# Reciprocals spread by GpSimd and a DMA transpose; value products behind the next scores; shifted maximum at once

**Profiler page.** How to read it: one execution, slowest core, us unless ns; L and a number is a source line. 1 busy time by engine, 2 the same in 40 slices (tenths; PEclk the granted TensorE clock), 3 DMA queues, 4 the chain that set the end, 5 groups by cost and what they waited for, 6 DMA issues and landing times. The chain is left out here.

```text
span 2008.0 us, 43654 instructions
## 1 busy us (share of the span) xinstructions
PE 1937.3 (96%) x13682; PEld 1069.4 (53%) x13682; DVE 1411.2 (70%) x2467; ACT 1161.9 (58%) x2007; POOL 667.0 (33%) x726
## 2 busy tenths in 40 slices
PE   7999988999999999999999998999999999999999
PEld 5444435666666666666666665444444444444444
DVE  5765638898988989898988986755556464546542
ACT  4333328888888888889888885532323232323321
POOL 1010005666666666666666664000000000000000
PEclk9999999999999999999999999899999999999999
DMA  6786769888887888888877885634435253434110
GB/s 224 201 223 193 219 186 251 192 201 187 204 186 191 198 190 195 190 203 186 201 189 193 194 191 127 218 120 155 136 133 171 98 193 113 144 126 149 66 42 21
DMA packets 528972, 341.49 MB, mean 170 GB/s; under 512 B 415824, under 2 KB 465104, under 8 KB 528848
## 3 DMA queue, kind: packets, MB, share of 16 engines
q1 hardware_dynamic: 510016, 295.45, 57.7%
q0 software_dynamic: 18896, 45.19, 7.2%
HBM read 216.20 MB, written 42.47 MB: 129 GB/s over the span
## 5 line engine op out<-in xcount | busy, mean ns | idle before, releaser
L955 DVE CUSTOM_DVE_ANT_0 biased<-ps_attend,skew 128x1024 f32<-128x1024 f32 x512 | 624.2, 1220 | 101.3 <-PE ps_attend L1067 89.9
L1084 PE MATMUL ps_attend<-ident,probs 128*128 128x128 f32 x3072 | 430.0, 277 | 29.6 <-ACT probs_T L1019 27.6
L1006 ACT ACTIVATE probs<-biased,neg_max 128x1024 f32<-128x1024 f32 x384 | 442.7, 1157 | 14.6 <-DVE neg_max L955 13.2
L1084 PEld LDWEIGHTS ps_attend<-ident,probs 128*128 128x128 f32 x3072 | 351.3, 141 | 154.8 <-ACT probs_T L1019 83.0
L1294 ACT ACTIVATE hidden<-ps_feed,b1T 128x512 f32<-128x512 f32 x128 | 87.9, 687 | 497.7 <-PE ps_feed L1463 497.6
L1463 PE MATMUL ps_feed<-xT,w_cut 128*128 128x512 f16 x1536 | 351.7, 380 | 4.3 <-issue 2.7
L1473 PE MATMUL ps_feed<-w_cut,h_cut 128*128 128x512 f16 x1536 | 349.8, 379 | 0.0
L1067 PE MATMUL ps_attend<-k_parts,q_parts 128*128 128x512 f16 x1024 | 309.6, 384 | 7.4 <-PEq L87 4.4
L882 POOL TENSOR_TENSOR qk_cut<-probs,qk_cut 128x1024 f16<-128x1024 f32 x128 | 275.0, 2148 | 10.6
L1047 PE MATMUL ps_attend<-probs_T,v_head 128*32 128x256 f32 x3072 | 273.4, 385 | 0.0
L1391 DVE CAST h_cut<-hidden 128x512 f16<-128x512 f32 x128 | 54.4, 425 | 281.8 <-ACT hidden L1294 281.8
(11 more groups left out here) (95 smaller groups left out, 1871.5 us busy)
## 6 DMA issues: line engine op xcount, KB each, us to landing
weights_in<-in_w SPq DMA_DIRECT2D x128, 512.0 KB, 4.8
skew<-rel_scratch SPq DMA_DIRECT2D x64, 960.0 KB, 5.6
q_parts<-q_scratch SPq DMA_DIRECT2D x64, 256.0 KB, 3.1
k_parts<-k_scratch SPq DMA_DIRECT2D x128, 128.0 KB, 2.8
c_in<-in_ctx SPq DMA_DIRECT2D x8, 1024.0 KB, 5.9
x_in<-in_x POOLq DMA_DIRECT2D x8, 1024.0 KB, 6.7
k_scratch<-qk_cut SPq DMA_DIRECT2D x32, 256.0 KB, 2.5
v_scratch<-v_out SPq DMA_DIRECT2D x32, 256.0 KB, 2.5
```

What stands on the lines that cost most here:

```text
L955: dve.tensor_tensor_reduce(out=biased[:, t % 4], in0=ps[:, 2 * (t % 2):2 * (t % 2) + 2].rearrange("p b k -> p (b k)"), in1=skew[:, p, at:a ...
L1006: act.activation(probs[:, slot_of(unit)], biased[:, unit % 4], ACT.Exp, bias=bias, scale=-1.0, accum_out=row_sum[:, par, tile:tile + 1]).t ...
L1084: ins = pe.transpose(bank[:, k * P:(k + 1) * P], probs[:, slot_of((t - LAG) % QT), kt * P:(kt + 1) * P], ident[:])
```

**Old kernel.**

| what | before |
|---|---|
| median of three runs | 2011.42 us |
| the profiled execution: time / span | 2009.57 us / 2008.0 us |
| busy in 700 to 1100 us: TensorE / VectorE / ScalarE / GpSimd | 387.56 / 358.19 / 357.91 / 263.27 us |
| DMA share, granted TensorE clock there | 0.83, 1.00 |
| bias pass L955, copy L971, both VectorE: mean | 1220 ns, 676 ns |
| ScalarE: exponential L1006, copy L1019: mean | 1157 ns, 575 ns |
| DMA transpose of probabilities: to landing, median | 3.2 us |
| VectorE starts in one head: bias 801.71, copy 802.85; copy 812.21, bias 812.81 | steps of 1.14 and 0.60 us |

**Computes.**

```python
scores = jnp.einsum('bhqd,bhkd->bhqk', query, key_) / jnp.sqrt(jnp.float32(D_K))
scores = scores + rel_bias.transpose(2, 0, 1)[None]
scores = jnp.where(mask, scores, -1000000000.0)
attn = jax.nn.softmax(scores, axis=-1)
x = jnp.einsum('bhqk,bhkd->bhqd', attn, value)
```

**Modification.** The reciprocals no longer pass through TensorE and a ScalarE copy. GpSimd repeats their upper and lower 16-bit halves in two copies, one DMA transpose turns both, and GpSimd writes the halves interleaved into `spread` in two more copies. So the bank rotation has 12 items per head instead of 15 places. The value steps move from behind the transposes of steps 5, 7, 1, 3 to between scores and transposes of steps 6, 0, 2, 4. The shifted maximum is computed right after the bias pass, ahead of the copy, and the multiplication of the output moves from step 4 to step 5 on VectorE.

```diff
@@ -665,29 +666,22 @@
     for t in range(QT):
         first_item.append(len(items))
         if (t - LAG) % QT in BY_DMA:
-            items.append(("hole", t, 0))
             continue
-        items += [("half", t, 0), ("half", t, 1)]
-        if t == 5:
-            items.append(("spread", t, 0))
+        items += [(t, 0), (t, 1)]
     PER = len(items)
     T_BANKS = 3
     assert PER % T_BANKS == 0
     ACT_HALVES = {(t, 0) for t in range(QT)} | {(6, 1)}
 
-    spread_idx = items.index(("spread", 5, 0))
-
     def item_exists_at(n, idx):
-        return items[idx][0] != "hole" and (not isinstance(n, int) or item_exists(n, idx))
+        return not isinstance(n, int) or item_exists(n, idx)
 
     def by_act(idx):
-        kind, t, h = items[idx]
-        return kind != "half" or (t, h) in ACT_HALVES
+        return items[idx] in ACT_HALVES
 
     def item_exists(n, idx):
-        kind, t, _ = items[idx]
-        behind = 1 if kind != "half" or t < LAG else 0
-        return kind != "hole" and 0 <= n - behind < NH
+        t, _ = items[idx]
+        return 0 <= n - (1 if t < LAG else 0) < NH
 
     def count(n, idx, engine=None):
 
...
@@ -724,8 +715,8 @@
             k -= T_BANKS
 
 
-    VALUES_NEXT = {5: (0,), 7: (1, 2, 3)}
-    VALUES_AFTER = {1: (4,), 3: (5, 6, 7)}
+    VALUES_NEXT = {6: (0,)}
+    VALUES_AFTER = {0: (1, 2, 3), 2: (4,), 4: (5, 6, 7)}
 
     with ExitStack() as ctx:
         sb = lambda name, shape, dt: ctx.enter_context(nc.sbuf_tensor(name, shape, dt))
...
@@ -740,7 +731,8 @@
         v_cut = sb("v_cut", [P, 2, 2, QT, DK], F16)
         row_sum = sb("row_sum", [P, 2, QT], F32)
         recip = sb("recip", [P, 2, QT], F32)
-        recip_rows = sb("recip_rows", [P, 2, CHUNKS, DK], F32)
+        recip_rows = sb("recip_rows", [P, 2, 2, CHUNKS, DK], U16)
+        recip_rows_T = sb("recip_rows_T", [P, 2, 2, P], U16)
         spread = sb("spread", [P, 2, QC], F32)
         probs_T = sb("probs_T", [P, 2, QT, LATER_TILES * P], F32)
         o_head = keep["o_head"]
...
@@ -759,7 +751,8 @@
         item_ready = sem("item_ready")
         read_act, read_dve = sem("read_act"), sem("read_dve")
         recip_done = sem("recip_done")
-        recip_repeated = sem("recip_repeated")
+        recip_repeated, recip_turned = sem("recip_repeated"), sem("recip_turned")
+        spread_ready = sem("spread_ready")
         scaled_max = sem("scaled_max")
         probs_high, probs_low = sem("probs_high"), sem("probs_low")
         probs_turned = [sem("probs_turned0"), sem("probs_turned1")]
...
@@ -828,10 +821,20 @@
                                            in_=probs_cut[:, 2 * u + part].rearrange("p a b -> p (a b)")
                                            ).then_inc(probs_turned[u], DMA)
 
+            def turn_reciprocals(n):
+
+                sp.wait_ge(recip_repeated, n * 2)
+                if not isinstance(n, int):
+                    settle(sp, sp_gate)
+                sp.dma_start_transpose(out=recip_rows_T[:].rearrange("p a u q -> p (a u) q"),
+                                       in_=recip_rows[:].rearrange("p a u c d -> p (a u c d)")).then_inc(recip_turned, DMA)
+
             def head(i, p):
                 n = i * 2 + p
                 if real(n, 1) and not (isinstance(n, int) and n == NH - 1):
                     scores_side(n + 1, 1 - p)
+                if real(n, 1):
+                    turn_reciprocals(n)
                 turn_probs(n, p, 0)
                 if real(n, 2):
                     values_side(n, p)
...
@@ -849,6 +852,7 @@
                     head(i, p)
             for p in range(2):
                 head(NH // 2 - 1, p)
+            turn_reciprocals(NH)
             for p in range(2):
                 sp.wait_ge(o_stored[p], s.H // 2 * DMA)
             load_attention(sp, s, scratch, keep, 0, keep["o_first_loaded"])
...
@@ -864,10 +868,23 @@
 
                 pool.wait_ge(recip_done, n)
                 if real(n, 2):
-                    pool.wait_ge(item_ready, count(n, spread_idx - PER))
+                    pool.wait_ge(recip_turned, (n - 1) * DMA)
                 settle(pool, pool_gate)
-                pool.tensor_copy(recip_rows[:], recip[:, 1 - p].rearrange("p (c u) -> p u c", u=2).unsqueeze(3)
-                                 .to_broadcast([P, 2, CHUNKS, DK])).then_inc(recip_repeated, 1)
+                halves = recip[:, 1 - p].bitcast(U16).rearrange("p (c u x) -> p x u c", u=2, x=2)
+                for x in range(2):
+                    pool.tensor_copy(recip_rows[:, x], halves[:, x].unsqueeze(3).to_broadcast([P, 2, CHUNKS, DK])
+                                     ).then_inc(recip_repeated, 1)
+
+            def spread_reciprocals(n, p):
+
+                pool.wait_ge(recip_turned, n * DMA)
+                if real(n, 2):
+                    pool.wait_ge(o_ready, n - 1)
+                settle(pool, pool_gate)
+                halves = spread[:, 1 - p].bitcast(U16).rearrange("p (q x) -> p x q", x=2)
+                for x in range(2):
+                    pool.tensor_copy(halves[:, x], recip_rows_T[:, x].rearrange("p u q -> p (u q)")
+                                     ).then_inc(spread_ready, 1)
 
             def cut_probs(n, u):
 
...
@@ -911,9 +928,11 @@
                         penalties(i, p, t)
                     if t == 2 and real(n, 1):
                         repeat_reciprocals(n, p)
+                    if t == 5 and real(n, 1):
+                        spread_reciprocals(n, p)
                     if t in (2, 6) and real(n):
                         cut_probs(n, t // 4)
-                    if t == 5 and real(n, 2) and real(n):
+                    if t == QT - 1 and real(n, 2) and real(n):
 
                         cut_and_store_head(pool, s, scratch, keep, n - 2, p)
                     if t == QT - 1 and real(n):
...
@@ -933,10 +952,10 @@
             def head(i, p):
                 n = i * 2 + p
                 for t in range(QT):
-                    if t == LAG + 1 and real(n, 2):
+                    if t == LAG + 2 and real(n, 2):
 
                         dve.wait_ge(values_ready, n - 1)
-                        dve.wait_ge(read_act, count(n, spread_idx - PER, "act"))
+                        dve.wait_ge(spread_ready, (n - 1) * 2)
                         if real(n):
                             dve.wait_ge(o_low, n - 1)
                         else:
...
@@ -956,11 +975,17 @@
                             out=biased[:, t % 4], in0=ps[:, 2 * (t % 2):2 * (t % 2) + 2].rearrange("p b k -> p (b k)"),
                             in1=skew[:, p, at:at + S][:, ::-1], scale=-1 / SCORE_SCALE, scalar=3e38, op0=ALU.add, op1=ALU.min,
                             accum_out=neg_max[:, col:col + 1]).then_inc(bias_done, 1)
+                    if t in BY_DMA and real(n):
+                        dve.wait_ge(bias_done, QT * n + t + 1)
+                        if real(n, 2):
+                            dve.wait_ge(probs_ready, QT * n + t - 2 * QT + 1)
+                        dve.tensor_scalar(neg_max_scaled[:, p, BY_DMA[t]:BY_DMA[t] + 1], neg_max[:, col:col + 1],
+                                          PROBS_LOG_SCALE, None, ALU.add).then_inc(scaled_max, 1)
                     if t == 1 and real(n, 1):
                         dve.wait_ge(probs_ready, QT * n)
                         dve.reciprocal(recip[:, 1 - p], row_sum[:, 1 - p]).then_inc(recip_done, 1)
                     for idx in range(first_item[t], PER if t == QT - 1 else first_item[t + 1]):
-                        kind, _, h = items[idx]
+                        _, h = items[idx]
                         if by_act(idx) or not item_exists_at(n, idx):
                             continue
                         m_par = p if t >= LAG else 1 - p
...
@@ -971,12 +996,6 @@
                         dve.tensor_copy(probs_T[:, m_par, 4 * h:4 * h + 4, columns(unit)],
                                         ps[:, 4 + idx % T_BANKS].rearrange("p (k q) -> p k q", q=P)
                                         ).then_inc(read_dve, 1)
-                    if t in BY_DMA and real(n):
-                        dve.wait_ge(bias_done, QT * n + t + 1)
-                        if real(n, 2):
-                            dve.wait_ge(probs_ready, QT * n + t - 2 * QT + 1)
-                        dve.tensor_scalar(neg_max_scaled[:, p, BY_DMA[t]:BY_DMA[t] + 1], neg_max[:, col:col + 1],
-                                          PROBS_LOG_SCALE, None, ALU.add).then_inc(scaled_max, 1)
             loops(dve, head, True)
 
         @block.scalar
...
@@ -1006,22 +1025,16 @@
                         act.activation(probs[:, slot_of(unit)], biased[:, unit % 4], ACT.Exp, bias=bias,
                                        scale=-1.0, accum_out=row_sum[:, par, tile:tile + 1]).then_inc(probs_ready, 1)
                     for idx in range(first_item[t], PER if t == QT - 1 else first_item[t + 1]):
-                        kind, _, h = items[idx]
+                        _, h = items[idx]
```

(54 more changed lines are left out.)

**Estimate beforehand.** The ring through VectorE was taken to bind at 14.45 us per head (TensorE unhindered 13.9); 14.3 us was taken, 0.25 to 0.3 us less over 64 heads, 18 us: 1993 us, 8 in 10 between 1970 and 2012 us.

**Effect.** Change in run time: +4.2%.

The median is 2096.74 us (2094.40 to 2100.36, four runs) against 2012.59 us: the ratio is 1.0425 (95% interval 1.0406 to 1.0445). The kernel became 84 us slower; 18 us faster was forecast.

The account below looks back on a forecast made before the run.

Parts of the forecast that it names:

- 18 us faster: Whole kernel: 0.25 to 0.3 us less per head over 64 heads, to 1993 us; chance of faster 0.72.
- GpSimd has room for three more short copies: GpSimd, attention stage: it was said to have room for the copies the change adds; no wait was counted for it.
- The extra DMA transpose has most of a head to land: DMA transpose of the reciprocals: its landing time was taken to be covered by most of a head.
- late transposed tiles for VectorE (2024 us): VectorE's two new waits outgrow those they replace: 14.75 us per head, 2024 us; chance of slower 0.16.
- crowded DMA queues: Part of the slower case: DMA transposes crowd queues already 83% busy; chance of slower 0.16.
- VectorE's wait for scores: VectorE waiting for TensorE's scores: 1.4 us should go, as the values no longer stand before them.
- ScalarE's for the shifted maximum: ScalarE's wait: taking the maximum at once removes most of 36.5 us / 27.4 heads = 1.3 us per head.
- 14.3 us per head: Attention stage: forecast time of one head after the change, against 14.55 us before.
- the sum: Ring through VectorE: 3.35 + 3.6 + 0.1 us and 3.35 + 3.95 + 0.1 us, 14.45 us in all; 14.3 us taken.
- the 3.35 us from a unit's scores to its transposed tile: Steps 0 and 4: VectorE gets its transposed tile some 3.35 us after scores began, behind three value steps and transposes.
- The new wait for late transposed tiles: VectorE, steps 0 and 4: 0.4 to 0.9 us twice per head, eating most of what was freed.

**Why the prediction was wrong.**

**The main cause.** The changed kernel is 4.25% slower (2096.74 us) because GpSimd, which runs its program in order, stands still for the store of the head's output that it has just issued, and its lateness delays SyncE, which issues the next head's loads. The diff moves this store from step 5 to step 7, right ahead of the wait for it: GpSimd waits 101.3 us there in the 400 us of the middle, 4.5 us of a 16.1 us turn in the head looked at. The rest of the turn, 11.6 us of work, has grown as well, by 1.2 us of new copies. The moved store alone, in the kernel before, gives 14.60 us per head and 2023.51 us; with the whole change it is 15.77 us per head, 1.17 us more, about what the new copies take (no run has the copies by themselves).

**A second ring behind it.** With the wait for the store alone moved two heads later, the kernel took 2114.72 us and not less. Then a second ring, a chain of work and waits that closes once per head, sets the pace: GpSimd reads the turned reciprocals in step 5 and waits 113.5 us of 400 for their DMA transpose (7.1 us in the changed kernel, where the first wait hides it). With this reading alone moved to the end of step 7 the kernel took 2035.65 us, and with both waits moved to where data and buffer are really needed, and nothing else of the change undone, 1978.31 us, against 2012.53 us before. Each wait is enough to lose the gain, and both must go.

**"GpSimd has room for three more short copies" is the step that failed.** By busy time there was room: GpSimd is busy for 264.94 of 400 us after the change, 10.4 us per head of 15.77 us (before, 263.27 us and 9.5 us per head). But it is not busy time that makes an engine the slowest. Its turn is work plus the waits that its own program order can't hide: 11.6 + 4.5 us. The prediction put these waits at nothing; it did not look at the line of the diff that moves the store, nor at the wait that follows it. It lay in plain sight: in the trace before, the store was followed by the second cut of probabilities (3.2 us) and by waits for others' results, behind which it landed. Moved alone in the kernel before, the store costs 11 us (2012.61 to 2023.51 us), since there the turn was shorter by the new copies; in the changed kernel there was no room left for it.

**"The extra DMA transpose has most of a head to land" did not hold either.** VectorE needs the result in the next head, but GpSimd reads it in step 5 of the same head, ahead of its second cut of probabilities. With the store wait moved away, the transpose was issued 0.63 us behind the 960 KB bias table and took 7.4 us to land; the second cut waited with it, and behind the cut SyncE's next loads: 15.7 us from one issue of the bias table to the next. With the store back in step 5 (and its wait left in step 7) this ring grew by the output's cut and store, and the kernel took 2187.37 us, 17.25 us per head. The Trainium skill, "DMA: Bandwidth & Descriptors", section "Queues, rings and completion order", says that each DMA engine takes up the descriptors of its ring in order. The runs agree: the same transpose landed in 2.6 us when it was issued 4.9 us after the bias table, and in 7.4 us right behind it.

**The named way to be slower was the wrong one.** The prediction feared late transposed tiles for VectorE (2024 us) and crowded DMA queues. The new order of value steps is not to blame: the kernel with both waits moved has it and is faster than before, and the old order put back in a kernel with the store wait moved changed 2114.72 to 2111.64 us. Nor is the DMA's total load: in the kernel with both waits moved the profile gives the DMA share as 1.07 in the middle, against 0.77 in the slow changed kernel. Single transfers did take longer (the bias table 5.3 us to landing before, 6.8 us in the changed kernel, 7.3 us in the fastest), but it is the late issue and the place of the waits that made this cost time.

**What was right in mechanism.** With both waits moved, VectorE's wait for scores (38.1 us in the middle) has gone and ScalarE's for the shifted maximum has fallen from 36.5 to 0.6 us; ScalarE no longer copies the spread reciprocals. The forecast of 14.3 us per head was for a kernel in which GpSimd holds nobody up. Such a kernel takes 13.85 us against 14.38 us before, so the sum was too high by 0.45 us. In that sum the 3.35 us from a unit's scores to its transposed tile were given as steps of 0.63, 1.44 and 1.01 us, which make 3.08 us; for the other 0.27 us it names no source. The new wait for late transposed tiles, put at 0.4 to 0.9 us twice per head, was 14.4 us in 28 instances, 0.5 us once per head. With its waits moved the change is worth some 34 us (2012.53 to 1978.31 us), not 18; how that divides between its parts was not measured. In the kernel as written the waits took this back and 84 us more.

**What to carry to other kernels.**

An engine's room is not its idle share: follow its program once around the loop and add work and the waits that stand in it, and compare that turn with the loop's period; in the slow kernels here GpSimd no longer waited for VectorE's or ScalarE's arithmetic but for DMAs, and that marked it as the one that set the pace, at 66% busy against TensorE's 87%. Place a wait for a DMA where its data or its buffer is next needed, not where it was issued, and ask of each in-order engine what stands behind the wait. When one wait is removed and nothing is gained, look for the next ring through the same engine before giving up the theory: here each of two had to be opened, and opening only the first made it 18 us slower.

**What the runs showed that I had not expected.**

The landing time of a small transfer depends on what was issued just ahead of it: the transpose of the reciprocals (128 x 512 elements of 16 bits) took 2.4 us at the least; its median was 2.6 us when it was issued 4.9 us after the 960 KB bias table, and 5.8 to 7.4 us in the kernels where it was issued right behind. That spread is larger than any latency that I had in my sum.

Moving the output's store two steps earlier, to where it had stood before, made the changed kernel slower, 2096.74 to 2187.37 us. It removed one wait of 4 us per head and put about 2.5 us (804.06 to 806.61 us in its trace) of the output's cut and store into the ring over the reciprocals' transpose, which the first wait had hidden.

The DMA share in the profile can pass 1: 1.07 in the fastest kernel, in which VectorE waits 1.2 us of 400 for the bias table. It counts the time that packets took, and here it did not tell how near the queues were to being the bound.
